# A decoder layer with routed experts: the last pairs' chain in another order, and the first expert's weights rounded inside the attention's last step

### What does this kernel compute?

```python
x = layernorm(x + attention(x, Wq, Wkv, Wo, bo))          # 16 sequences of 128 tokens, D = 256, 16 heads of 64
x = layernorm(x + mlstm(x, ctx, ctx, gates, rms_scale))   # 4 heads: gate sums, running maximum, decay mask, RMS norm
xn = layernorm_core(x) * gamma + beta
probs = softmax(xn @ Wr + br);  scores, idx = top_k(probs, 2)            # 8 experts
full = [relu(xn @ W1[e] + b1[e]) @ W2[e] + b2[e] for e in range(8)]      # F = 1024
c = relu(b1) @ W2 + b2
out = layernorm(x + sum_k scores_k * (full[idx_k] - c[idx_k] + c.sum(0)))
```

### Which lines change?

The drain's units get another order on all engines: the last pair's gates go ahead of the choice of pair A, and the last pair's norm ahead of the choice of pair Y. The first expert's raw weights are loaded ahead of the head norm in the last pair's third step, ScalarE rounds them in the last step, around its copy of `pT`, and VectorE splits them around the last `oT`. For that `wo_hi` and `qT` exchange their places in the arena. The second expert's first split moves from VectorE to GpSimd, where the other one is. The last pair's `u` gets an area of its own (over `pT`), and the numbers of dummy multiplications change.

```diff
@@ -112,7 +112,7 @@
         wq_hi, wkv_hi, wo_hi = (
             over(4 * at, arena_at, name, n)[:, :].rearrange("p (c n) -> p c n", c=c)
             for at, name, n, c in ((0, "wq_hi", KC * INNER, KC), (KC * INNER, "wkv_hi", 2 * KC * INNER, KC),
-                                   (3 * KC * INNER, "wo_hi", IC * D, IC)))
+                                   (4 * KC * INNER, "wo_hi", IC * D, IC)))
         wq_raw = arena3[:, 0:KC * INNER].rearrange("p (c n) -> p c n", c=KC)
         wo_raw = arena3[:, KC * INNER:KC * INNER + IC * D].rearrange("p (c n) -> p c n", c=IC)
         wk_raw = work[:, 0:KC * INNER].rearrange("p (c n) -> p c n", c=KC)
@@ -125,8 +125,10 @@
             off[0] += n
             return v
 
-        carve(arena, 3 * KC * INNER + IC * D)
+        carve(arena, 3 * KC * INNER)
         qT = carve(arena, IC * 2 * S).rearrange("p (c t) -> p c t", c=IC)
+        assert off[0] == 4 * KC * INNER == 2 * W_WORDS
+        carve(arena, IC * D)
         kT = carve(arena, IC * 2 * S).rearrange("p (c t) -> p c t", c=IC)
         v_sb = carve(arena, 2 * INNER).rearrange("p (b n) -> p b n", b=2)
         pT = carve(arena, 8 * S)
@@ -146,7 +148,8 @@
         bo_rep = carve(arena2, D)
         assert off[0] == 6400
         AUG = P + 2
-        u = carve(arena2, 2 * KC * AUG).rearrange("p (n e) -> p n e", e=AUG)
+
+        u2 = [area.rearrange("p (n e) -> p n e", e=AUG) for area in (carve(arena2, 2 * KC * AUG), pT[:, 0:2 * KC * AUG])]
         gmax, softp = [carve(arena2, 2 * S)[0:XH, :] for _ in range(2)]
 
 
@@ -392,9 +395,12 @@
                     of("k", i + 1, 2) + of("w", i, 0, 1))
 
         A, Y, Z = PAIRS - 3, PAIRS - 2, PAIRS - 1
-        DRAIN = [("w", Z, 1, 0), ("C", Z), ("w", Z, 1, 1), ("N", A), ("T", Y), ("L", A), ("X", Z), ("U", Y, 0), ("G", Z),
-                 ("R", A), ("U", Y, 1), ("T", Z), ("B", Z), ("S", Z), ("U", Z, 0), ("U", Z, 1), ("N", Y), ("L", Y),
-                 ("R", Y), ("N", Z), ("L", Z), ("R", Z)]
+        DRAIN = [("w", Z, 1, 0), ("C", Z), ("w", Z, 1, 1), ("T", Y), ("X", Z), ("U", Y, 0), ("G", Z), ("U", Y, 1), ("N", A),
+                 ("L", A), ("B", Z), ("S", Z), ("T", Z), ("R", A), ("U", Z, 0), ("U", Z, 1), ("N", Y), ("L", Y), ("N", Z),
+                 ("L", Z), ("R", Y), ("R", Z)]
+
+        def u_of(p):
+            return u2[p == Z]
 
         def step(s):
 
@@ -585,16 +591,16 @@
                 pool.wait_ge(w_split, part + 1)
                 load_raw(1, part)
 
-            def rest_of_second():
-
-                both = w_ring[:, 1, W_WORDS:2 * W_WORDS].rearrange("p (g k n) -> p g k n", k=2, n=D)
-                pool.wait_ge(y_rows_ready, 1)
-                pool.wait_ge(w_rounded, 4)
-                pool.tensor_tensor(both[:, :, 1, :], w_raw[:, KC * F:2 * KC * F].rearrange("p (g n) -> p g n", n=D),
-                                   both[:, :, 0, :].bitcast(F32), ALU.subtract).then_inc(w_split, 1)
-                pool.wait_ge(w_split, 4)
-                for part in range(2):
-                    load_raw(2, part)
+            def rest_of_second(part):
+
+                n = (512, D)[part]
+                both = w_ring[:, 1, part * W_WORDS:(part + 1) * W_WORDS].rearrange("p (g k n) -> p g k n", k=2, n=n)
+                pool.wait_ge(w_rounded, part + 3)
+                pool.tensor_tensor(both[:, :, 1, :], w_raw[:, part * KC * F:(part + 1) * KC * F]
+                                   .rearrange("p (g n) -> p g n", n=n), both[:, :, 0, :].bitcast(F32), ALU.subtract)\
+                    .then_inc(w_split, 1)
+                pool.wait_ge(w_split, part + 3)
+                load_raw(2, part)
 
             def split(e, part):
 
@@ -664,36 +670,38 @@
                         mask(i - 2, 1)
                     if s == 0 and i >= 1:
                         rstd_of_pair(i - 1)
+                    if (i, s) == (Z, 2):
+                        done(pool, ("v", Z, 1, 1))
+                        for part in range(2):
+                            load_raw(0, part)
                     if s == 2 and i >= 2:
                         head_norm(i - 2)
                     if s == 3 and i >= 3:
                         scatter(i - 3)
                     if s == 3 and i >= 2:
                         both_norms(i - 2)
-                    if (i, s) == (Z, 2):
-                        done(pool, ("v", Z, 1, 1))
-                        load_bias(0)
-                        for part in range(2):
-                            load_raw(0, part)
-            scale_xn(A)
-            rstd_of_pair(Z)
             for b in range(2):
                 mask(Y, b)
+            rstd_of_pair(Z)
+            scale_xn(A)
+            load_bias(0)
             load_bias(1)
-            scatter(A)
+            load_after_first(0)
             head_norm(Y)
-            load_after_first(0)
+            load_after_first(1)
             for b in range(2):
                 mask(Z, b)
+            scatter(A)
             both_norms(Y)
+            head_norm(Z)
             scale_xn(Y)
-            load_after_first(1)
-            head_norm(Z)
             both_norms(Z)
             load_bias(2)
             scatter(Y)
             scatter(Z)
-            rest_of_second()
+            pool.wait_ge(y_rows_ready, 1)
+            for part in range(2):
+                rest_of_second(part)
             for part in range(2):
                 split(2, part)
             pool.wait_ge(route_ready, 1)
@@ -946,12 +954,12 @@
                     weights_transposed(n)
                     run(after)
                     weighted_sums(n)
-            pauses = {("N", A): 10, ("T", Y): 4, ("L", A): 6, ("R", A): 3, ("U", Z, 0): 22, ("R", Y): 20, ("N", Z): 34,
-                      ("R", Z): 20}
+            pauses = {("X", Z): 13, ("L", A): 3, ("B", Z): 20, ("R", A): 4, ("U", Z, 0): 4, ("N", Y): 24, ("L", Y): 3,
+                      ("N", Z): 14, ("L", Z): 3, ("R", Y): 5, ("R", Z): 14}
             for un in DRAIN:
                 fill(pauses.get(un, 0))
                 run([un])
-            fill(55)
+            fill(36)
 
 
             def slot_transposes(j, z):
@@ -1084,10 +1092,10 @@
                     nc.scalar.copy(gtok[:, p % 2, :], src[:, 0:4 * XH]).then_inc(freed, 1)
                 elif kind == "U":
                     b, = a
-                    if p > 0:
+                    if 0 < p < Z:
                         act.wait_ge(var2_ready, p)
                     u_b = src[:, 0:KC * AUG].rearrange("p (c e) -> p c e", c=KC)
-                    nc.scalar.copy(u[:, KC * b:KC * (b + 1), :], u_b)
+                    nc.scalar.copy(u_of(p)[:, KC * b:KC * (b + 1), :], u_b)
                     nc.scalar.activation(xn_all[:, 2 * p + b, :].rearrange("p (c e) -> p c e", c=KC), u_b[:, :, 1:P + 1],
                                          ACT.Square).then_inc(freed, 1)
 
@@ -1174,8 +1182,12 @@
                         decays(i - 2, 1)
                     if s == 1 and i >= 3:
                         choice_exp(i - 3)
+                    if (i, s) == (Z, 3):
+                        round_early(0, 0)
                     act.wait_ge(pT_done, n + 1)
                     nc.scalar.copy(pT, ps_pT).then_inc(pT_copied, 1)
+                    if (i, s) == (Z, 3):
+                        round_early(0, 1)
                     copies(after[:1])
                     if n + 1 < STEPS * PAIRS:
                         exponentials(n + 1, 1)
@@ -1188,16 +1200,13 @@
             for b in range(2):
                 decays(Y, b)
             copy_unit(("C", Z))
-            act.wait_ge(wo_done, B)
-            for part in range(2):
-                round_early(0, part)
-            copy_unit(("N", A))
             copy_unit(("X", Z))
-            choice_exp(A)
             copy_unit(("U", Y, 0))
             soft_gates(Z)
             copy_unit(("U", Y, 1))
+            copy_unit(("N", A))
             exp_of_m(Z)
+            choice_exp(A)
             copy_unit(("S", Z))
             for b in range(2):
                 decays(Z, b)
@@ -1206,10 +1215,11 @@
             for b in range(2):
                 copy_unit(("U", Z, b))
             copy_unit(("N", Y))
+            copy_unit(("N", Z))
             choice_exp(Y)
+            act.wait_ge(var2_ready, PAIRS)
             for part in range(2):
                 round_early(1, part)
-            copy_unit(("N", Z))
             choice_exp(Z)
 
             def round_xg(j, par):
@@ -1342,15 +1352,13 @@
                                              float(HD) ** -0.5, to, ALU.mult, ALU.mult)\
                         .then_inc(ring_free[place[un][odd][0]], 1)
 
-            u_v = u[:, :, 1:P + 1].rearrange("p n (z e) -> p n z e", z=2)
-
             def head_sums(p):
                 for b in range(2):
                     read(dve, ("U", p, b))
                 sq = xn_all[:, 2 * p:2 * p + 2, :].rearrange("p b (h e) -> p (b h) e", h=XH)
                 for z in range(2):
                     heads = slice(z, None, 2)
```

(28 more changed lines are left out.)

### Where does the old version spend its time?

How to read it: one execution, slowest core, us unless ns; L and a number is a source line. 1 busy time by engine, 2 the same in 40 slices (tenths; PEclk the granted TensorE clock), 3 DMA queues, 4 the chain that set the end, 5 groups by cost and what they waited for, 6 DMA issues and landing times.

```text
span 767.7 us, 15240 instructions
## 1 busy us (share of the span) xinstructions
PE 704.7 (92%) x5152; PEld 615.4 (80%) x5153; DVE 476.0 (62%) x1095; ACT 332.5 (43%) x994; POOL 261.5 (34%) x215
## 2 busy tenths in 40 slices
PE   7798999999999999998989989999999999997980
PEld 6788887879889798896869978888888888786750
DVE  3635536677858767787779745555555555453476
ACT  5575776666776767677433012222122222121112
POOL 1300010121405032050733555276069300438664
PEclk9899999999999999998867999999999999998965
DMA  9467594731110020101422244245134411113124
GB/s 311 104 227 246 180 303 157 225 106 42 33 52 29 16 69 3 42 28 43 165 75 91 76 151 152 69 156 165 34 123 132 141 41 40 63 38 100 52 70 157
DMA packets 68497, 82.68 MB, mean 108 GB/s; under 512 B 5932, under 2 KB 59736, under 8 KB 68440
## 3 DMA queue, kind: packets, MB, share of 16 engines
q1 hardware_dynamic: 59800, 52.54, 21.3%
q0 software_dynamic: 8640, 29.38, 11.7%
HBM read 45.04 MB, written 36.86 MB: 107 GB/s over the span
## 4 chain that ended last, share of the span: by engine, by line
PE 77%; DVE 6%; ACT 6%; POOL 5%; issue 3%; DMA 1%; POOLq 0%; SPq 0%; ACTq 0%; DVEq 0%
PE bank L1004 15%; PE bank L752 8%; PE bank L754 7%; PE bank L753 7%; PE bank L974 5%; PE bank L976 5%; PE bank L975 5%; PE bank L984 4%; PE bank L872 4%; PE bank L931 4%; PE bank L911 3%; PE bank L923 3%; ACT arena L1104 3%; POOL arena L721 2%; PE bank L960 1%
## 5 line engine op out<-in xcount | busy, mean ns | idle before, releaser
L1004 PE MATMUL bank<-w_ring,hidT_hi 128*128 x320 | 122.0, 414 | 6.1 <-issue 5.0
L1223 ACT ACTIVATE hidT_hi<-bank 128x512 fp32r<-128x512 f32 x80 | 43.5, 596 | 181.1 <-PE bank L984 171.5
L1104 ACT ACTIVATE arena<-bank,negmx 128x128 f32<-128x128 f32 x256 | 90.8, 377 | 6.8 <-DVE negmx L1258 6.8
L1004 PE MATMUL bank<-w_ring,hidT_lo 128*128 x320 | 84.4, 284 | 0.0
L1636 DVE TENSOR_REDUCE work<-bank 128x256 f32<-128x512 f32 x40 | 27.7, 691 | 86.0 <-PE bank L1004 74.6
L1630 DVE TENSOR_TENSOR arena<-bank,b_rep 128x512 f32<-128x512 f32 x80 | 55.3, 691 | 41.0 <-PE bank L976 39.7
L1004 PEld LDWEIGHTS bank<-w_ring,hidT_hi 128*128 128x128 f32 x320 | 61.2, 191 | 18.2 <-issue 6.8
L974 PE MATMUL bank<-w_ring,xgT_hi 128*128 x160 | 66.9, 418 | 4.5 <-DVE xgT_lo L1649 2.8
L626 POOL TENSOR_TENSOR rsq<-ssq,neghalf 128x8 f32<-128x8 f32 x8 | 13.2, 1646 | 158.0 <-DVE ssq L1360 157.8
L1004 PEld LDWEIGHTS bank<-w_ring,hidT_lo 128*128 128x128 f32 x320 | 61.8, 193 | 1.9
L976 PE MATMUL bank<-w_ring,xgT_lo 128*128 x160 | 62.9, 393 | 0.0
(11 more groups left out here) (253 smaller groups left out, 1898.8 us busy)
## 6 DMA issues: line engine op xcount, KB each, us to landing
xg_dram<-zeros SPq DMA_DIRECT2D x9, 2176.0 KB, 8.6
w_raw<-in_L_ffn_W_dram POOLq DMA_DIRECT2D x16, 1024.0 KB, 6.6
y_dram<-zeros SPq DMA_DIRECT2D x2, 2560.0 KB, 10.7
work<-xg_dram SPq DMA_DIRECT2D x40, 128.0 KB, 2.1
y_dram<-work SPq DMA_DIRECT2D x40, 128.0 KB, 1.7
b_rep<-in_L_ffn_b_dram POOLq DMA_DIRECT2D x8, 512.0 KB
work<-gmax_dram SPq DMA_DIRECT2D x14, 256.0 KB, 3.6
arena<-in_x_dram SPq DMA_DIRECT2D x8, 256.0 KB, 2.7
```

What stands on the lines that cost most here:

```text
L1004: last = pe.matmul(o, l, r, start=c == 0 and l is both[0], stop=c == FC - 1 and l is both[0])
L1104: last = nc.scalar.activation(probs[:, n % 2, h * S:(h + 1) * S], ps_score[:, h * S:(h + 1) * S], ACT.Exp, bias=negmx[:, n % 2, h:h + 1], ...
```

### What were the times without the change?

| what | value |
|---|---|
| time, median of 3 runs | 769.62 us (768.43 to 770.09) |
| profiled execution: time, span | 769.5 us, 767.7 us |
| TensorE (PE) busy | 704.7 us, 92% |
| VectorE (DVE) busy | 476.0 us, 62% |
| ScalarE (ACT) busy | 332.5 us, 43% |
| GpSimd (POOL) busy | 261.5 us, 34% |
| chain that ended last | PE 77%, DVE 6%, ACT 6%, POOL 5% |
| last attention high part `oT_hi` (ACT) starts | 374.26 us |
| first expert matmul (PE, L974) starts | 449.25 us |

### What did the forecast say?

A chain of small operations, mostly on VectorE, was taken to bound the kernel between the last attention step and the first expert tile. 5.4 + 1.5 - 1.5 made about 5.4 us less: 764.2 us, range 760.0 to 767.5.

### What happened to the run time?

The kernel needs nearly the same time, 0.28% less.

The changed kernel takes 767.08 us against 769.23 us (medians of 20 runs each): ratio 0.9972, with a 95% interval from 0.9960 to 0.9984. It is 2.15 us faster, where 5.4 us were forecast. Its executions, all of them in the fast state, differ with the mean clock that TensorE was granted (1.0 is full speed): the 12 with 0.954 or more have a median of 766.06 us, the 8 with 0.952 or less one of 768.33, and the profiled one (0.950; 768.75 us, span 767.0) is of the second kind. Its attention ran 1.8 us later than in the profile of before already at the last but one `oT_hi` (365.96 against 364.19 us). Of that, 0.55 us is there at the first `oT_hi` (34.99 against 34.44), and 1.22 us comes from one attention step, from 73.31 to 86.21 us, in which the granted clock was 0.50 between 76 and 78 us (1.00 before).

The account below looks back on a forecast made before the run.

Parts of the forecast that it names:

- That VectorE's work sets the end: Between last attention step and first expert tile: VectorE works in written order, so anything there not needed yet delays the end.
- The size of VectorE's loss: VectorE's chain after the attention: splits of 7.9 us leave, a norm of 2.5 us comes in, net 5.4 us less.
- That the new order closes 1 to 2 us of waits: Drain: the last pair's gates and logits run while VectorE chooses for the pair before, closing 1 to 2 us of waits.
- The dummies ahead of the maxima: TensorE, ahead of the maxima's spreading: 20 dummy multiplications, priced from 4.71 us, of which 1 to 2 us would show.
- The low clock: TensorE in thinner waits: fills take twice as long, 4.7 and 8.2 us more, about 772 us; slower by over 0.2%: 0.06.
- The first split in VectorE's idle 2.41 us: Last attention step: the first split goes into VectorE's 2.41 us wait for the last high part, costing next to nothing.
- The rounding on ScalarE: Last attention step: rounding fits into ScalarE's idle 5.62 us ahead of the copy of pT and behind that copy.
- The shorter last fill: Ahead of the first expert tile: dummies go from 55 to 36, 12.53 to some 8.2 us, not holding the tile.

### Why was the prediction wrong?

**What it said.** 5.4 us faster, 764.2 us. Measured were 2.15 us (767.08 against 769.23, ratio 0.9972, 0.9960 to 0.9984).

**The main cause.** Most of the work that VectorE lost turned into waits behind dummy multiplications that stand in TensorE's written order. From the last low part of the attention to the last slots, VectorE's own work fell by 6.4 us (54.72 to 48.31), and its waits grew by 4.6 (6.69 to 11.31), so the stretch shrank by 1.8. The largest of the new waits, 4.02 us for the ranks of pair A (the third from the end), is the price of the 20 dummies ahead of the spreading of the last pair's maxima: with these left out it fell to 0.55 us, all waits to 6.47 us, and the stretch from 59.62 to 56.09 us. With them the time was 767.08 us, without them 765.93; the intervals of the ratios overlap (0.9972 and 0.9961), so it is the trace that shows this cause. The times speak for it where the 14 dummies ahead of the last ranks were left out as well: 764.82 us, ratio 0.9947 (0.9932 to 0.9963), some 1.9 us below the changed kernel.

**That VectorE's work sets the end**, so that whatever is taken out of its order shortens the drain, was the step that failed. With the weights part alone in the old order, 5.55 us of VectorE's work left the drain, and the time stayed (769.0 us, ratio 0.9998, 0.9986 to 1.0010): the last pair's sums and norm started at the end of 44 and 68 dummy instructions, as before, and VectorE's waits grew by 3.92 us. The trace of the kernel before had it already. The chain that ended last (start, us, engine, what) runs through one of the three splits and then, from 412 us on, mostly through dummies (L931); the splits at 408 and 426 us stand beside it:

```profile
384.55 2.20 DVE w_ring L1473
...
412.44 7.47 PE bank L931 x40
...
420.26 7.69 PE bank L931 x68
...
430.18 4.57 PE bank L931 x40
...
435.32 12.38 PE bank L931 x110
```

So 32.1 of the 75 us of that chain between 374 and 449 us were dummies. Tried alone, the weights part took the two splits beside the chain out of the drain, and put another split, of 2.28 us too, where the one on the chain had stood. The new order brought other dummies: in the changed kernel the chain holds 7.3 us of them, 6.20 ahead of the maxima, and there VectorE's work did count, as the next paragraph shows.

**The size of VectorE's loss** was about right: 5.4 us forecast, 6.4 measured as the work in that stretch. The splits are 5.3 us of it (7.88 before, 2.56 still there); the other 1.1 us, which nobody forecast, are other operations that ran shorter. In the new order the weights part is also worth that much in time: with the order changed and the weights part undone the kernel took 773.32 us, and the change as a whole takes 767.08; by the ratios (1.0046 and 0.9972) that is some 5.7 us. So neither part is worth its sum alone: weights alone nothing, the order with its dummies alone 3.5 us of loss (0.0046 of 769.2), both together a gain of 2.15.

**That the new order closes 1 to 2 us of waits** failed as a term of its own. It was taken from which operations could overlap in VectorE's order, apart from the work that stood there and from the dummies that were put into TensorE's order with it. Alone, with its dummies, the order cost 3.5 us; on top of the weights part it gained 2.0 (ratios 0.9998 and 0.9972).

**The dummies ahead of the maxima** were seen, and mis-sized: 1.5 us in the sum, some 3.5 us measured as the fall of VectorE's wait behind them (4.02 to 0.55) from one trace to the other; the ratios of the times show 0.8. They took 6.34 us, at a granted clock of 0.72, and not 4.71; in another place of the kernel before, 40 such instructions took 7.62 us at 0.59. And the ranks of pair A stand behind them as well as the maxima. The 14 dummies ahead of the last ranks were left out of the sum: they took 6.19 us at 0.52 and ended at 434.10 us, and VectorE waited 1.63 us.

**The low clock**, the prediction's way to a slower kernel, was put at about 772 us, though its two prices, 4.7 and 8.2 us on top of 764.2, make 777.1. It came in part: the 40 instructions ahead of the maxima took 1.6 us more than priced, the last fill no more.

**The first split in VectorE's idle 2.41 us** nearly fitted: it holds the last low part by 0.9 us, but from the last but one high part to the last low part it took 10.48 us against 10.69, so nothing was lost there; why that step was shorter was not tried. **The rounding on ScalarE** fitted.

**The shorter last fill** took 8.28 us, as forecast (8.2), and let the first transposes start 9.61 us behind the last slots (445.67 - 436.06) in place of 11.25 (447.54 - 436.29). But TensorE then waited 2.69 us for the gathered rows, and the next matmuls started 0.43 us apart in place of 0.23, which gave it back: the second tile's transposes come 15.80 us behind the slots, 15.82 before. With 50 dummies in place of 36 the matmuls were fast, and that stretch took 14.48 us; the time didn't show it (ratio 0.9972 again, 0.9959 to 0.9986).

**Not the exchange of places.** Alone it left the time as it was (ratio 0.9989, 0.9977 to 1.0001). What stays open is a difference of one to three microseconds between trace and times: stretches shorter by 1.6 us (weights part alone) and 3.5 us (no dummies ahead of the maxima) showed as 0.2 and 0.8 us in the ratios. A trace is one execution. The landing of the first weights moves the start of the attention by up to 1.6 us (7.72 to 9.32), and in two of the eight traces, those of the changed kernel and of the one with 50 dummies, one early attention step at a lowered clock took 12.90 us in place of 11.68. Whether that is all of it was not tried.

### What carries over to other kernels?

Before work is taken off an engine, look whether that work lies on the chain that ended last, and what each following unit would wait for if that engine were done earlier. Waiting that is written as instructions, such as dummy multiplications, counts as busy and hides in every busy share; its count has to be tuned anew with each change of the chain, and the time that a count takes goes with the clock. Two parts of one change can be worth nothing or less alone and pay together; four runs tell it, with neither part, each alone and both, and a sum of separate terms doesn't. Split a stretch into an engine's own work and its waits, before and after: that shows at once whether a gain was used or waited away.

### What did the runs show of the hardware that was not expected?

The same 20 dummies (40 instructions) took 4.71 us in one place before the change (granted clock 1.00) and 6.34 in another after it (0.72), and 28 instructions took 3.37 us at 1.00 or 6.19 at 0.52; a fill that is written in counts has no fixed length. The granted clock of the changed kernel was 0.66 from 447 to 452 us, behind TensorE's idle 2.69 us: the first nine starts there, 0.43 us apart, are the low level, 1.2 GHz, where 0.23 is the high one, 2.4 GHz.

VectorE and GpSimd held each other up. In the changed kernel one and the same VectorE operation on the same shapes took 0.69 and 1.63 us:

```profile
405.85 0.69 DVE L1377 TENSOR_TENSOR arena<-arena,rms_rep 128x512 f32<-128x512 f32 x1
...
414.71 1.63 DVE L1377 TENSOR_TENSOR arena<-arena,rms_rep 128x512 f32<-128x512 f32 x1
```

```profile
414.01 1.79 POOL L644 TENSOR_TENSOR arena<-arena,norms 128x512 f32<-128x512 f32 x1
```

The slow one lies beside GpSimd's scaling of pair Y's rows, which itself took 1.79 us where it took 1.26 for pair A. The Trainium skill, SBUF — State Buffer, "Who interferes with whom", says that a VectorE instruction with two inputs from SBUF contends with a GpSimd instruction that reads SBUF; this trace agrees, with 0.94 us lost on VectorE and 0.53 on GpSimd. Before the change a split ran beside the same pair's scaling, and took 3.31 us in place of 2.28, so this loss moved to another operation. Which engine lost went with which started second: there GpSimd's operation started first (408.25 against 408.36 us) and took its 1.26 us; in the kernel with the new order alone the split started first (409.69 against 409.86) and took 2.29, and GpSimd's operation took 3.24 us, where it took 1.36 for pair A.
